# A prologue put in another order ahead of sixteen attention passes: halves, PSUM reads, and a convolution inside the FFN

## The chip, the core and the metric

One core of a Trainium2 chip runs the kernel. Its engines are TensorE (PE, with its weight loads shown apart as PEld), VectorE (DVE), ScalarE (ACT), GpSimd (POOL) and SyncE (SP, which issues the transfers). The metric is the device time of one execution in microseconds; lower is better.

## The reference

The input x is 1024 tokens of 256 features. It is normed, and the result goes through a sparse attention of 32 heads and through a ternary-weight FFN; both are added to x. Cut to what matters here:

```python
xn = layernorm(x)
xr = rms_norm(xn, rms_w)                       # input of the attention
q, k, v = split(xr @ w_qkv)                    # 32 heads of 64
ck = einsum(k + k_pos, kc_w) + kc_b            # blocks of 64 tokens become one key
cv = einsum(v + v_pos, vc_w) + vc_b
comp  = softmax(mask(q @ ck)) @ cv             # compressed attention
local = local_attention(q, k, v)               # window of 128
cw = sigmoid(xr @ w_comb + b_comb)
attn = ((cw0 + cw1) * local + cw2 * comp) @ w_out
ffn = gelu(xn @ ternary(w1).T + b1) @ ternary(w2).T + b2
return x + attn + ffn
```

Everything is 32-bit. Where a product has to be exact to fp32, the operands are split into a rounded part (`_h`) and a remainder (`_l`), and TensorE sums two or three products of the fast 32-bit type fp32r.

## The kernel before

The instructions of each engine are written out by hand in one stream per engine, and semaphores order the streams against each other. No scheduler moves anything: an instruction that waits holds back all that stands behind it on its engine.

The program has a prologue and then sixteen passes, one for each **pair** of heads. A pass computes the attention of its pair and, between these steps, projects k, v and q of the next pair (`L439`), builds the next pair's convolution input `kvb` (`L912`), convolves it over 64 positions with `conv_w` (`L457`) and adds its product with `out_w` (`L607`) to the accumulator `acc`. The convolution's result `conv_s` (`L973`) opens the next pass, at the matmul `L617`.

The prologue, in the order of the code: load x into `acc` in four transfers; statistics of the eight 128-token tiles (`L875`, `L878`), two square roots on ScalarE (`L716`), scaled tiles `xr` (`L892`); 16 transposes on TensorE (`L431`) into the two-bank `ring`; each transposed block is read twice from PSUM, into `xr_T` and into the rounded `xr_h` (`L720`, `L721`, `L918`, `L919`), and the remainder `xr_l` is the difference of the two, tokens 0 to 511 on DVE (`L924`) and 512 to 1023 on POOL (`L350`). The second norm `xc` is computed by DVE (`L927`). Then the projections k, v, q of pair 0 (`L439`), the gate logits g (`L486`, plain fp32 with `xr_T`), the transposes of `xc` mixed with pair 0's convolution in four pieces of 32 matmuls, the turned v (`L448`), the rounding of the FFN weights (DVE `L954`, `L955`, then ACT `L752`), and the FFN in two halves of 512 tokens: eight blocks h (`L509`), each followed by a gelu on ACT (`L762`), a rounded copy (`L765` or `L982`) and a remainder (`L985`), then two output blocks f (`L522`). After the second half TensorE computes the first scores of pair 0 (`L542`), DVE masks them (`L1010`) and ACT exponentiates them (`L779`).

POOL computes the remainders of the projection weights (`L314`), the masks and other constants (`L321` to `L344`), its half of `xr_l`, half of pair 0's `kvb` (`L366`), the bias of `acc` (`L377`) and the second pair's weight split. `conv_w` slot 1 lies over the early buffers `raw` and `g_h`, `g_l`, so that pair 1's 4 MB of weights may only be loaded once the FFN is done:

```python
sp.wait_ge(filled[1], pro("f1_1") // 2 + 1)
load_conv(1, 1)
```

## Time and profile before

| what | us |
|---|---|
| median of 3 runs | 581.70 (581.46 to 582.97) |
| the profiled execution's own time | 580.68 |
| its span in the trace | 579.0 |
| PE busy | 531.0 (92%) |
| DVE busy | 395.4 (68%) |
| ACT busy | 296.9 (51%) |
| POOL busy | 175.8 (30%) |
| transfers | 82.65 MB, mean 143 GB/s |

Times of rows are counted from the start of the span. The profiled execution took 1.68 us more than its span, and 1.02 us less than the median. Busy time is an average over parts that have different limits, so the prologue (up to about 85 us) and the passes behind it have to be read apart. A row of the timeline merges equal instructions that follow each other; what stands in brackets at its end is how long the engine had been idle before it and who ended that.

### The profile page before, as it was taken

Reading aid. Unit: us, or ns where it says so; the run is one execution under the profiler, and the core shown is the slowest. Engines: PE = TensorE matmul, PEld = TensorE weight load, DVE = VectorE, ACT = ScalarE, POOL = GpSimd, SP = SyncE. Lnnn points to the kernel's source line nnn. Section 1 sums busy time; section 2 is a strip of 40 time slices with the busy share of each in tenths; the row PEclk is TensorE's granted clock in tenths of the full one; section 3 lists DMA queues with packets and bytes.
Section 4 is the critical chain, followed back from the end, with each engine's and each line's share of the span. In section 5 each row is a group of like instructions: output and inputs, shape, how many; then the busy total and the mean of one; then the engine's idle time right before and its main releaser. Section 6 shows DMA issues by size and latency. Waiting matters only on the chain.

```text
span 579.0 us, 21264 instructions
## 1 busy us (share of the span) xinstructions
PE 531.0 (92%) x8966; PEld 403.7 (70%) x8966; DVE 395.4 (68%) x1258; ACT 296.9 (51%) x860; POOL 175.8 (30%) x236
## 2 busy tenths in 40 slices
PE   4687998899999999999999999999999999999965
PEld 4475885767677777777677767676777777776744
DVE  6866757485767767585858585868576675858563
ACT  1527636545464727274654555554646373636452
POOL 6691002415050414222232324140505142322131
PEclk9699999999999999999999999999999999999979
DMA  7900019361524435260708080716243342600002
GB/s 293 354 31 1 2 27 424 162 267 65 218 115 160 173 108 222 69 264 16 316 3 329 4 326 6 283 50 233 99 186 147 137 195 80 252 12 2 3 2 74
DMA packets 19679, 82.65 MB, mean 143 GB/s; under 512 B 4736, under 2 KB 8960, under 8 KB 11008
## 3 DMA queue, kind: packets, MB, share of 16 engines
q1 hardware_dynamic: 19584, 81.29, 35.9%
q8 instruction: 71, 1.16, 0.8%
q14 instruction: 24, 0.20, 0.1%
HBM read 80.24 MB, written 1.05 MB: 140 GB/s over the span
## 4 chain that ended last, share of the span: by engine, by line
PE 40%; DVE 39%; issue 11%; ACT 8%; DMA 1%; SPq 0%; DVEq 0%; ACTq 0%
DVE kvb L912 13%; PE bank L607 11%; PE bank L574 9%; PE bank L457 6%; DVE s_neg L1010 5%; ACT turned_o L795 4%; PE bank L564 4%; PE bank L542 3%; PE bank L597 2%; DVE acc L1047 2%; DVE turned_o L1052 2%; PE bank L586 2%; PE bank L439 1%; DVE c_p L1084 1%; DVE c_f L1082 1%
## 5 line engine op out<-in xcount | busy, mean ns | idle before, releaser
L392 POOL TENSOR_TENSOR prob_pad<-prob_pad,rloc 128x384 f32<-128x384 f32 (+1 forms) x128 | 100.4, 800 | 324.3 <-DVE rloc L1041 324.2
L779 ACT ACTIVATE prob_pad<-s_neg,ncol 128x192 f32<-128x192 f32 (+1 forms) x256 | 111.9, 438 | 52.7 <-DVE ncol L1010 51.2
L795 ACT COPY turned_o<-bank 128x512 f32<-128x512 f32 (+1 forms) x128 | 65.0, 560 | 65.0 <-PE bank L564 64.9
L439 PE MATMUL bank<-xr_h,pw_h 128*128 128x512 f32 x192 | 82.3, 429 | 9.9 <-ACT v_T L701 4.5
L912 DVE TENSOR_TENSOR kvb<-bank,pos_T 64x512 f32<-64x512 f32 x124 | 85.2, 687 | 3.7 <-PE bank L439 0.5
L1047 DVE TENSOR_TENSOR acc<-acc,bank 128x512 f32<-128x512 f32 x64 | 44.0, 688 | 56.0 <-PE bank L607 55.8
L1010 DVE CUSTOM_DVE_ANT_0 s_neg<-bank,mask_l 128x192 f32<-128x192 f32 (+1 forms) x256 | 75.0, 344 | 5.1 <-PE bank L542 1.6
L439 PE MATMUL bank<-xr_l,pw_h 128*128 128x512 f32 x192 | 75.9, 395 | 0.0
L439 PE MATMUL bank<-xr_h,pw_l 128*128 128x512 f32 x192 | 75.6, 394 | 0.0
L457 PE MATMUL bank<-conv_w,kvb 128*32 128x64 f32 x4096 | 70.7, 221 | 1.3 <-issue 1.3
L607 PE MATMUL bank<-out_w,turned_o 128*128 128x256 f32 x256 | 63.8, 392 | 3.2 <-DVE turned_o L1052 3.2
L457 PEld LDWEIGHTS bank<-conv_w,kvb 128*32 128x32 f32 x4096 | 60.3, 110 | 9.2 <-issue 5.9
L607 PEld LDWEIGHTS bank<-out_w,turned_o 128*128 128x128 f32 x256 | 46.0, 189 | 16.4 <-DVE turned_o L1052 8.7
L439 PEld LDWEIGHTS bank<-xr_h,pw_h 128*128 128x128 f32 x192 | 36.4, 190 | 22.9 <-ACT v_T L701 6.6
L779 ACT ACTIVATION_READ_ACCUMULATOR prob_pad<-s_neg,ncol 128x1 f32 x256 | 47.9, 187 | 0.0
L564 PEld LDWEIGHTS bank<-ident,prob_pad 64*128 64x128 f32 x960 | 34.9, 138 | 17.5 <-issue 14.8
L564 PE MATMUL bank<-ident,prob_pad 64*128 64x64 f32 x960 | 43.0, 228 | 2.2 <-POOL prob_pad L392 2.2
L439 PEld LDWEIGHTS bank<-xr_l,pw_h 128*128 128x128 f32 x192 | 36.3, 189 | 8.6
L1052 DVE COPY turned_o<-bank 128x512 f32<-128x512 f32 x32 | 22.1, 692 | 29.5 <-PE bank L574 18.1
L439 PEld LDWEIGHTS bank<-xr_h,pw_l 128*128 128x128 f32 x192 | 36.7, 191 | 5.7
L574 PE MATMUL bank<-turned_o,kqv 128*64 128x128 f32 x480 | 34.3, 285 | 2.7 <-ACT turned_o L795 1.7
L574 PE MATMUL bank<-turned_o,v_tok 128*64 128x128 f32 x480 | 33.3, 279 | 1.1
(156 smaller groups left out, 772.4 us busy)
## 6 DMA issues: line engine op xcount, KB each, us to landing
conv_w<-in_conv_dram SPq DMA_DIRECT2D x64, 1024.0 KB, 9.3
proj_w<-in_proj_dram SPq DMA_DIRECT2D x16, 384.0 KB, 3.7
raw<-in_w_dram SPq DMA_DIRECT2D x2, 1024.0 KB, 10.8
out_w<-in_L_attn_w_out_dram SPq DMA_DIRECT2D x16, 128.0 KB, 2.1
acc<-in_L_attn_inp_dram SPq DMA_DIRECT2D x4, 256.0 KB, 3.5
pos_T<-in_pos_dram SPq DMA_DIRECT2D x1, 1024.0 KB, 7.7
out_dram<-acc SPq DMA_DIRECT2D x4, 256.0 KB, 2.2
conv_b<-in_bias_dram SPq DMA_DIRECT2D x16, 16.0 KB, 12.1
```

Source lines behind the costliest of these rows:

```text
L392: pool.tensor_tensor(out=prob[:, b % 4, :, lo:KW], in0=prob[:, b % 4, :, lo:KW], in1=rloc[:, b].unsqueeze(2).broadcast_to([P, 2, KW - lo]) ...
L439: last = pe.matmul(ps[:], w[:, kt, j, :], x[:, kt, half * 512:half * 512 + 512], start=(n == 0), stop=(n == len(parts) - 1))
L457: last = pe.matmul(p_conv[g:g + 32, 0:64], kvb[:, t, 32 * kv:32 * kv + 32], conv_w[slot][:, t, 64 * kv:64 * kv + 64], start=(t < 2), stop= ...
L564: last = pe.transpose(p_pt[sub][:, n:n + 64], prob_pad[q, f:f + P], ident[q, q])
L574: last = pe.matmul(p_o[64 * h:64 * h + 64, (b % 4) * P:(b % 4 + 1) * P].rearrange("p (s n) -> p s n", s=2), v_tok[s][:, b - 1 + c, 64 * h: ...
L607: last = pe.matmul(ps[:, m * DIM:(m + 1) * DIM], o_T[:, half, c:c + P], out_w[s][:], start=True, stop=True)
L779: act.activation(prob[:, b % 4, h, lo:KW], s_neg[:, b % 2, h, lo:KW], ACT.Exp, bias=ncol[:, b, h:h + 1], scale=-1.0, accum_out=lsum[:, b, ...
L795: act.copy(turned_o[:, 0, sub, lo:], p_pt[sub][:, lo:]).then_inc(pt_evac, 1)
L912: dve.tensor_tensor(out=kvb[r, :, c:c + NB // 2], in0=ps[r, :].rearrange("p (n t) -> p t n", t=CBS), in1=pos, op=ALU.add).then_inc(bd2_rea ...
L1010: ins = dve.tensor_tensor_reduce(out=s_neg[:, b % 2, h, lo:KW], in0=p_sim[h][:, (b % 2) * 256 + lo:(b % 2) * 256 + KW], in1=mask_l[:, 1 if ...
L1047: dve.tensor_tensor(out=a, in0=a, in1=ring[j % 2][:], op=ALU.add).then_inc(emptied[j % 2], 1)
L1052: dve.tensor_copy(o_T[:, half], p_o[:]).then_inc(o_evac, 1)
```

## The change

The prologue is rebuilt; the text of a pass stays as it is, but for the transfers of the first pass, the instruction `load_table(Exp)` that stood in the loop, and a wait for `pos_T`.

- The norm is computed by halves of four tiles, and PE transposes a half when its four tiles are there. The transposes go to four banks that are free at this point (`xq`), not through the ring.
- ACT writes `xr_h` from PSUM, and DVE computes `xr_l` from PSUM in one instruction. `xr_T` is gone. POOL has no share in it, and its `pw_l` waits until DVE has written all `xr`.
- POOL's masks and constants stand behind the weight split of pair 1.
- The second norm is a scaling of `xr` by the RMS root, on ACT.
- The gate logits are three fp32r products with split `wcomb`, 48 matmuls in the place of 16.
- The rounding of w1 is cut in two; w2's cast stands behind the second gelu.
- Pair 0's convolution stands in the FFN's first half, a quarter behind every second block h.
- Pair 0's first scores stand ahead of the last two output blocks, on PE, DVE and ACT.
- 23 warming matmuls in the place of 18, and 2 and 3 more behind the two halves' transposes.
- Inputs x, rms_w and b1 are laid out on the host so that each partition reads one run. `pos_T` of pair 0 is loaded ahead of the FFN weights and the rest behind conv 0. The convolution weights of pair 2 are loaded after pair 0's convolution, ahead of those of pair 1.

```diff
-WARM = 18
+WARM, WARM_HALF, WARM_SPLIT = 23, 2, 3
@@ SP
-            sp.dma_start(pos_T[:], pos_d).then_inc(pos_in, 16)
+            sp.dma_start(pos_T[:, 0:1], pos_d[:, 0:1]).then_inc(pos0_in, 16)
...
             load_conv(0, 0)
+            sp.dma_start(pos_T[:, 1:], pos_d[:, 1:]).then_inc(pos_in, 16)
...
+            sp.wait_ge(conv_evac, 1)
+            load_conv(2, 0)
+            load_bias(2, 0)
             sp.wait_ge(filled[1], pro("f1_1") // 2 + 1)
             load_conv(1, 1)
@@ POOL
+                if q == 0:
+                    pool.wait_ge(xr_ready, T)
                 split_low(slot, q, 0)
...
-            pool.wait_ge(xr_T_ready, 4)
...
-                pool.tensor_tensor(out=xr_l[:, kt, 512:1024], in0=xr_T[:, kt, 512:1024], in1=xr_h[:, kt, 512:1024],
-                                   op=ALU.subtract).then_inc(x_split[1], 1)
@@ PE
+            for half in range(2):
+                pe.wait_ge(xr_ready, 4 * half + 4)
+                for kt in range(KT):
+                    tr4([xr[:, 4 * half + j, kt * P:kt * P + P] for j in range(4)])(xq[2 * half + kt]).then_inc(xt_done, 1)
+                warm(WARM_SPLIT if half else WARM_HALF)
...
+                        parts = [(x, w, kt) for kt in range(KT) for x, w in ((xr_h, wc_h), (xr_h, wc_l), (xr_l, wc_h))]
...
+                    if g == 0 and ft % 4 == 0:
+                        pe.wait_ge(wt_ready, 1 + ft // 4)
                     item_pro(f"h{g}_{ft}", f)
+                    if g == 0 and ft % 2 == 1:
...
+                        m = ft // 2
+                        last = conv(0, 16 * m, 16 * m + 16)
...
+                if g == 1:
...
+                    sims(0, 0, 0)
@@ ACT
+                    act.activation(xr_h[:, kt, 512 * half:512 * half + 512], xq[n][:], ACT.Copy,
+                                   scale=rms_c[:, kt:kt + 1]).then_inc(xh_ready, 1)
...
+            def layer_normed(b):
+                act.activation(xc[:, b], xr[:, b], ACT.Copy, scale=stat[:, 5, b:b + 1]).then_inc(xn_ready, 1)
...
+                    if n == 1:
+                        cast(2, w2_T[:], w2_s)
@@ DVE
+            link(bn_stats(0, 4))
+            var_eps(0)
+            last = bn_stats(4, 6)
+            mean_square(0)
+            link(bn_stats(6, 8))
+            var_eps(1)
+            both_scales(0)
+            normed(0)
+            normed(1)
+            mean_square(1)
+            normed(2)
+            normed(3)
+            both_scales(1)
+            for b in range(4, T):
+                normed(b)
...
+                    dve.scalar_tensor_tensor(out=xr_l[:, kt, c], in0=xq[n_q][:], scalar=rms_c[:, kt:kt + 1], in1=xr_h[:, kt, c],
+                                             op0=ALU.mult, op1=ALU.subtract).then_inc(x_split[half], 1)
...
+            ternary(0, w1_s[:, :, 0:512])
...
+            xn_low(0, 0)
+            xn_low(0, 1)
+            ternary(0, w1_s[:, :, 512:1024])
+            xn_low(1, 0)
+            xn_low(1, 1)
...
+                    conv_out(0, 0, 0)
+                else:
+                    dve.wait_ge(consts, 4)
+                    scores(0, 0)
+                    scores(0, 1)
```

How TensorE's stream stands from the gate logits to the first block h, before. `wcomb,xr_T` are the gate logits, `conv_w,kvb` quarters of pair 0's convolution, `ident,xr_xn` the transposes of the second norm, `ident,v_T` the turned v:

```order
L486 MATMUL bank<-wcomb,xr_T 128x96 x16
L457 MATMUL bank<-conv_w,kvb 32x64 x32
L431 MATMUL bank<-ident,xr_xn 128x128 x8
L457 MATMUL bank<-conv_w,kvb 32x64 x32
L431 MATMUL bank<-ident,xr_xn 128x128 x8
L457 MATMUL bank<-conv_w,kvb 32x64 x32
L448 MATMUL bank<-ident,v_T 128x64 x16
L457 MATMUL bank<-conv_w,kvb 32x64 x32
L509 MATMUL bank<-xn_h,w_T 128x512
```

The same place now, from the last gate product to the first quarter of the convolution (new line numbers: 517 gate, 440 transposes, 457 v, 533 blocks h, 466 convolution):

```order
L517 MATMUL bank<-wc_h,xr_l 128x96
L440 MATMUL bank<-ident,xr_xn 128x128 x16
L457 MATMUL bank<-ident,v_T 128x64 x16
L533 MATMUL bank<-xn_h,w_T 128x512
L533 MATMUL bank<-xn_l,w_T 128x512
L533 MATMUL bank<-xn_h,w_T 128x512
L533 MATMUL bank<-xn_l,w_T 128x512
L533 MATMUL bank<-xn_h,w_T 128x512
L533 MATMUL bank<-xn_l,w_T 128x512
L533 MATMUL bank<-xn_h,w_T 128x512
L533 MATMUL bank<-xn_l,w_T 128x512
L466 MATMUL bank<-conv_w,kvb 32x64 x32
```

All four quarters of the convolution moved from between the transposes to behind the blocks h1, h3, h5 and h7.

POOL's stream ahead of its share of `xr_l`, before; the rows are the last of the constants (`ck_bd`, `cv_f`, `cv_bd`, `pc_T` are zeroed buffers), then `xr_l` and the build of `kvb`:

```order
L338 AFFINE_SELECT block_m<-block_m 32x128 x6
L341 MEMSET ck_bd 128x32
L342 MEMSET cv_f 128x128
L343 CAST cv_bd<-cv_f 128x128
L344 CAST pc_T<-cv_f 128x1024
L350 TENSOR_TENSOR xr_l<-xr_T,xr_h 128x512 x2
L366 TENSOR_TENSOR kvb<-k_T,pos_T 64x64x8 x2
```

And now, between the same split of the projection weights and the same build:

```order
L319 CAST pw_h<-proj_w 128x384 x2
L323 TENSOR_TENSOR pw_l<-proj_w,pw_h 128x384 x2
L331 CAST wc_h<-wcomb 128x192
L333 TENSOR_TENSOR wc_l<-wcomb,wc_h 128x192
L348 TENSOR_TENSOR kvb<-k_T,pos_T 64x64x8 x2
L348 TENSOR_TENSOR kvb<-v_T,pos_T 64x64x8 x2
```

The constants are gone from here, and `xr_l` is no longer POOL's; the split of `wcomb` has come in.

## Rows read from the trace of the kernel before

**Rows 1.** The page, part 5, one group of the whole span.

```profile
L457 PE MATMUL bank<-conv_w,kvb 128*32 128x64 f32 x4096 | 70.7, 221 | 1.3 <-issue 1.3
```

**Rows 2.** Windows of 1 us: engines' busy time, then granted clock, DMA share, GB/s.

```profile
12.00:13.00 1.00, 0.00 (x0) 0.00 (x0) 1.00 (x3) 0.00 (x0) 0.88 (x3) 0.55 0.93 393
25.00:26.00 1.00, 1.00 (x4) 0.81 (x3) 1.00 (x4) 0.35 (x1) 0.04 (x1) 0.62 1.03 434
```

**Rows 3.** Timeline of PE, prologue: start us, length us, what, xcount [idle before].

```profile
22.72 0.76 PE L439 MATMUL bank<-xr_h,pw_h 128*128 128x512 f32 x1 [3.81 <-issue]
...
34.84 3.71 PE L486 MATMUL bank<-wcomb,xr_T 128*128 128x96 f32 x32
...
39.51 1.09 PE L431 MATMUL bank<-ident,xr_xn 128*128 128x128 f32 x8
...
49.07 0.50 PE L509 MATMUL bank<-xn_h,w_T 128*128 128x512 f32 x1 [1.42 <-ACT w_T L752]
...
53.62 0.50 PE L509 MATMUL bank<-xn_h,w_T 128*128 128x512 f32 x1
...
54.65 0.39 PE L509 MATMUL bank<-xn_h,w_T 128*128 128x512 f32 x1
...
58.78 0.28 PE L522 MATMUL bank<-w_T,g_h 128*128 128x256 f32 x1
...
67.10 0.40 PE L509 MATMUL bank<-xn_h,w_T 128*128 128x512 f32 x1
...
84.25 0.77 PE L542 MATMUL bank<-k_T,q_T 64*64 64x128 f32 x16
84.95 0.29 PE L617 MATMUL bank<-sel,conv_s 128*64 128x16 f32 x4
```

**Rows 4.** DVE L892: durations ns min/median/max, first and last start.

```profile
L892 DVE TENSOR_SCALAR xr_xn<-acc,mv,stat x8: 395/513/1147, 10.5 to 14.3; 128x256 f32<-128x256 f32 x8
```

**Rows 5.** Timeline of DVE in the prologue.

```profile
3.55 1.43 DVE L875 BATCH_NORM_STATS2 bn<-acc 128x6 f32<-128x256 f32 x4 [3.55 <-DMA acc<-in_L_attn_inp_dram]
...
7.66 0.64 DVE L878 BATCH_NORM_AGGREGATE mv<-bn 128x2 f32<-128x6 f32 x8
...
20.48 2.13 DVE L924 TENSOR_TENSOR xr_l<-xr_T,xr_h 128x512 fp32r<-128x512 f32 x2
...
47.26 1.28 DVE L954 TENSOR_SCALAR raw<-raw,wstat 128x2048 f32<-128x2048 f32 x1
...
53.11 0.69 DVE L985 TENSOR_TENSOR g_l<-s_neg,g_h 128x512 fp32r<-128x512 f32 x1 [2.30 <-ACT g_h L765]
```

**Rows 6.** Timeline of ACT in the prologue.

```profile
47.10 1.91 ACT L752 ACTIVATE w_T<-raw 128x2048 fp32r<-128x2048 f32 x1
...
53.60 0.69 ACT L762 ACTIVATE v_T<-bank,b_c 128x512 f32<-128x512 f32 x1
54.32 0.62 ACT L765 CAST g_h<-v_T 128x512 fp32r<-128x512 f32 x1
...
85.91 1.28 ACT L779 ACT_TABLE_LOAD   x1 [9.61 <-issue]
```

**Rows 7.** Timeline of POOL in the prologue.

```profile
10.30 2.10 POOL L314 TENSOR_TENSOR pw_l<-proj_w,pw_h 128x384 fp32r<-128x384 f32 x2
...
22.05 3.00 POOL L350 TENSOR_TENSOR xr_l<-xr_T,xr_h 128x512 fp32r<-128x512 f32 x2
```

**Rows 8.** Timeline of PE in pair 0's pass.

```profile
105.07 1.10 PE L457 MATMUL bank<-conv_w,kvb 128*32 128x64 f32 x64 [0.62 <-issue]
...
119.27 0.29 PE L617 MATMUL bank<-sel,conv_s 128*64 128x16 f32 x4
```

**Rows 9.** Timeline of PE in pair 1's pass.

```profile
136.62 1.10 PE L457 MATMUL bank<-conv_w,kvb 128*32 128x64 f32 x64
...
149.91 0.29 PE L617 MATMUL bank<-sel,conv_s 128*64 128x16 f32 x4
```

**Rows 10.** Window of 2 us in pair 0's pass, columns as in rows 2.

```profile
94.00:96.00 2.00, 1.69 (x18) 1.11 (x17) 1.91 (x4) 1.37 (x5) 0.00 (x0) 1.00 0.94 397
```

More of the change, by code:

```diff
@@ L543, in sims, with warm @@
                     last.then_inc(sim_done, 1)
+            pe.wait_ge(consts, 2)
+            def warm(n):
+                for _ in range(n):
+                    pe.matmul(p_pt[1][:, 0:P], ident[:], ident[:], start=True, stop=True)
+            warm(WARM)
+            for half in range(2):
[3 more added lines that the diff above has]
+                warm(WARM_SPLIT if half else WARM_HALF)
@@ new lines, in _ @@
+            pe.wait_ge(w_split, 4)
+            for half in range(2):
+                pe.wait_ge(x_split[half], KT)
+                item_pro(f"k{half}", project(1, half))
+            for half in range(2):
+                item_pro(f"v{half}", project(2, half))
+            for half in range(2):
+                item_pro(f"q{half}", project(0, half))
+            pe.wait_ge(wsum, 2)
+            pe.matmul(p_pt[1][:, 0:2], ones[:], wstat[:, 0:2], start=True, stop=True).then_inc(wtot, 1)
+            pe.wait_ge(comb_split, 2)
@@ new lines, in _, with f @@
+            for g in range(2):
+                def f(ps, g=g):
+                    for j in range(4):
+                        parts = [(x, w, kt) for kt in range(KT) for x, w in ((xr_h, wc_h), (xr_h, wc_l), (xr_l, wc_h))]
+                        for n, (x, w, kt) in enumerate(parts):
+                            last = pe.matmul(ps[:, j * 96:(j + 1) * 96], x[:, kt, (4 * g + j) * P:(4 * g + j + 1) * P], w[:, kt],
+                                             start=(n == 0), stop=(n == len(parts) - 1))
+                    return last
+                item_pro(f"g{g}", f)
@@ L745, in _, with cast @@
             take("t0", 0, item_pro("t0")).then_inc(emptied[0], 1)
-            for n_w, (w_T, w_s) in enumerate(((w1_T, w1_s), (w2_T, w2_s))):
-                act.wait_ge(wq_ready, n_w + 1)
-                if n_w == 0:
-                    act.wait_ge(filled[1], pro("xn3") // 2 + 1)
-                else:
-                    act.wait_ge(filled[1], pro("g1") // 2 + 1)
-                act.activation(w_T[:], w_s, ACT.Copy, bias=-ROUND).then_inc(wt_ready, 1)
-            act.wait_ge(small_in, 64)
+            def cast(n, w_T, w_s):
+                act.wait_ge(wq_ready, n + 1)
+                act.activation(w_T, w_s, ACT.Copy, bias=-ROUND).then_inc(wt_ready, 1)
+            act.wait_ge(filled[1], pro("xn3") // 2 + 1)
+            for n in range(2):
+                cast(n, w1_T[:, :, 512 * n:512 * n + 512], w1_s[:, :, 512 * n:512 * n + 512])
+            act.wait_ge(small_in, 48)
             act.wait_ge(bd_ready, 4)
@@ L844, in pair @@
                     exps(p + 1, 1)
+            load_table(ACT.Exp)
             act.wait_ge(consts, 4)
@@ L891, in _, with bn_stats, col @@
[L891 to L892 removed]
+            def bn_stats(b0, b1):
+                for b in range(b0, b1):
+                    if b % 2 == 0:
+                        dve.wait_ge(x_in[b // 2], 16)
+                    last = dve.bn_stats(out=bn[:, b], in_=acc[:, b])
+                return last
+            def col(n, h):
+                return stat[:, n, 4 * h:4 * h + 4]
```

349 lines of the change are left out of this document (159 added, 190 removed).

## The prediction

> **What bounds the kernel now.** I read the page first, then the granted clock in windows, then each engine's timeline, and last the passes of pair 0 and pair 1 against each other. TensorE is busy 92% of the span, but not in the prologue: the first projection starts only at 22.72, and the marker of a new pass (`L617`) first comes at 84.95 [rows 3]. The reader should see four gaps. First, TensorE waits for `xr_l`: POOL ends `pw_l` at 12.40 (10.30 + 2.10), does constants, and starts its half of `xr_l` at 22.05, ending at 25.05 [rows 7]. DVE's half runs 20.48 to 22.61 [rows 5], and TensorE starts on it. Second, the granted clock falls to its lower level, 1.2 of 2.4 GHz, after the warming matmuls end (0.55 on average in the microsecond from 12), and is back only in the microsecond from 25 (0.62) [rows 2]; the idle engine had little but transposes in between. Third, 10.5 us lie between the last gate product (38.55) and the first block h (49.07), filled by 4.4 us of convolution, transposes and waits, the last one, 1.42, for the cast of w1 [rows 3]. Fourth, pair 0's pass takes 34.32 (84.95 to 119.27), pair 1's 30.64 (119.27 to 149.91) [rows 3, 8, 9]; the table load for exp, 1.28, stands there at 85.91 on ACT [rows 6].
>
> I therefore build the new prologue forward from landed x to `L617`, with durations of rows, and keep the start times of the old one for comparison.
>
> **Part A, to the first projection: 22.72 becomes 16.7.** The statistics of the first four tiles end at 4.98; the last end just before 7.66, the eight aggregates take 0.64 [rows 5], and the eight small operations with two roots behind them take the 2.2 us from 8.30 to 10.50, where scaling starts [rows 4, 5]. Now these small operations run once for each half, the first half's in the gaps of the landing x. Undisturbed, a scaled tile costs 0.40 (least of eight; the median 0.51 was taken beside POOL's `pw_l`, which now waits) [rows 4, 7]. Both halves' small operations, one of them ahead of tiles 2 and 3, put the first half's last tile at 12.1 and the second's at 14.1. Transposes take 0.55 for four at the upper clock (1.09 for eight) [rows 3]. ACT rounds each block in about 0.7, as its 512-column gelu does (0.69) [rows 6], and DVE subtracts in 0.7 to 1.06 (0.69 alone, 2.13 for two beside POOL) [rows 5]. The first half's `xr_l` is done at 15.7, POOL's `pw_l` at 14.1 + 2.1 = 16.2 [rows 7]; with 0.5 for their contention k0 starts at 16.7. Gain 6.0. The second half's remainder is done at 17.6, before k0's six matmuls end at 18.1.
>
> The new table load for gelu stands ahead of these casts. The load's row is 1.28 [rows 6], and after the second root (11.4) ACT is free at 12.9, when the first transposes have just ended. The Trainium skill, "ScalarE: Activation LUTs", section What ACT_TABLE_LOAD costs, says that each switch costs 2.66 us with its drain; by that page the first cast would be 1.2 us later and k0 about 0.8 later, while the trace has only the load itself on the engine.
>
> **Part B, projections and gates: gain 1.5.** Before, 15.8 us (22.72 to 38.55) [rows 3]. Now 36 products at the upper clock, about 0.25 each with the waits for ring banks between them, end at 25.1, since the absolute sums on ACT are interleaved so that k and v are still taken within a block's time. Then the gates: before, 16 fp32 products, each two rows, 3.71 for 32 [rows 3], so 0.116 a row. Now 48 fp32r products of 96 columns, each with a load of 128 columns. The bounds: 0.116 each, as one such row (5.6 us), and 0.232, as a whole fp32 product of this shape (11.1). I take the lower, since both fp32r shapes in the trace take one row per product. That is 1.9 us more than before. The gates end at 31.0.
>
> The Trainium skill, "TensorE: Matmul & The Clock Gate", section Back-to-back issue gap, states some 81 ns for a load with a product of 128 columns. By that page the 48 would take 3.9 us, and the sum would end 1.7 us lower.
>
> **Part C, to the first block h: gain 2.9.** Before, 10.5 us. Now there is no convolution here (4 x 1.10 by the price in rows 9): two transposed blocks in turn, each 0.55, rounded on ACT, subtracted on DVE (0.69) [rows 3, 5]. Between the second and third remainder DVE rounds half of w1, two passes at about 0.7 (half of 1.28 for 2048 columns) [rows 5], so the fourth remainder ends at 36.3; turned v to 37.0, its copy to 37.6, half the cast of w1 (half of 1.91) [rows 6] to 38.65. Second norm on ACT: eight tiles at some 0.4 between q0 and the gates' end, hidden; if the gates were at the page's price it would begin to show.
>
> **Part D, first FFN half: loss 1.9.** Before, 18.03 (49.07 to 67.10) [rows 3]. The bound of a pair of blocks was ACT: two gelus and a copy, 0.69 + 0.62 + 0.69, 2.0 [rows 6]. With a convolution quarter TensorE needs 1.03 (53.62 to 54.65 [rows 3]) + 0.95 + 1.10 = 3.1 for it, and becomes the bound: 4 x 3.05 = 12.2 to the first block f, at 50.85. W2's cast, 1.91, now lies behind the second gelu, in TensorE's convolution. Blocks f then take 7.7 (the old 8.3 less the wait for the last remainder, ready at 52). Next half at 58.55: 19.9 us.
>
> **Part E, second half: gain 0.7.** Before, 17.85 (67.10 to 84.95) [rows 3], the last 0.70 being the scores (84.25 to 84.95). They move ahead of the f blocks, where TensorE waited anyway for the last remainders. `L617` stands at 75.65.
>
> **Part F, pair 0's pass: gain 3.7.** Scores' exponentials and the table load now lie beside the f blocks, so ACT and DVE enter the pass as in pair 1. At the second convolution quarter pair 0 is at +20.12, pair 1 at +17.35 (105.07 - 84.95, 136.62 - 119.27); 0.62 of the difference is a wait that the profile leaves at "issue" [rows 8, 9]. The whole span has 1.3 us of these for this line [rows 1]. They fall where two convolution loads keep the transfers near full (0.94, 397 GB/s) [rows 10]; pair 2's weights are now loaded before. I take the whole 34.32 - 30.64 = 3.68. The new order puts pair 1's 4 MB behind nothing: at 397 GB/s some 10.6 us and 1 us of start, against TensorE's need at about +12.6. A margin of 1 us.
>
> **The sum.** 6.0 + 1.5 + 2.9 - 1.9 + 0.7 + 3.7 = 12.9. POOL's bias, weight split and 9.65 us of constants now lie beside DVE's remainders in parts C and D, and a two-input operation there takes up to 1.06 for 0.69 [rows 5]. Four to eight of them on the path are 0.4 to 3; most of part D is covered by TensorE, so I deduct 0.9. **Gain 12.0**: the profiled execution's own 580.68 becomes 568.7 and the median, 1.02 above it, 569.7.
>
> **The rivals.** (1) Gates dear: at 0.232 each another 5.5 us on the path, gain 6.5, 575.2; half-way, 572.5. For it: no fp32r product under 256 columns is in the trace. Against: rows of fp32r cost by their columns in the shapes seen. Chance 0.17. (2) Pair 0 keeps its length: the early exponentials save nothing because the pass is held by pair 1's weights or by instruction waits: gain 8.3, 573.4. For it: the 1 us margin. Against: steady passes reload 4 MB without waiting. Chance 0.12. (3) The gain is larger, 14 to 16 (566.7): x lands earlier, gates cheap. Chance 0.08. (4) Slower: TensorE's clock stays at 1.2 GHz from the first projection into the FFN, as it did for 13 us before, since blocks and quarters are now cut smaller with waits between. There are 42 us of TensorE work from 16.7 to 58.55, some 30 of it busy; at the lower level each us of it costs one more, and from 12 us of such work on the gain is gone. For all of it: 18 slower, near 600. Against: before, the clock rose 3 us into the projections and stayed there through the gaps of up to 1.4 us behind them [rows 2, 3]. Chance 0.03. (5) The prologue's gain meets a stall as long in the passes, no change: only the shared transfers could do it, and they have slack. Chance 0.02.
>
> **How the numbers follow.** The forecast (gain 10 to 14, 567.7 to 571.7) has 0.58. Below 566.5 I leave 0.07; above 574, which takes in rival 2 and half of rival 1, 0.12. Two kernels 0.3% apart can barely be told from each other here, 1.7 us. Faster by more: 0.95; within: 0.02; slower: 0.03.
>
> **What would show it.** First projection near 16.7 with the granted clock at the upper level; gates' 48 rows in 5.6 us; first block h at 38.6; TensorE nearly without idle time from h0 to the next half, at 58.5; no table load behind `L617` near 75.6; pair 0's pass near 30.6 us without a wait at the convolution. The prediction is wrong if the clock falls between the halves' transposes, if the gates take 8 us or more, or if pair 0's first convolution quarter waits for its weights.

## The result, and the profile after

The changed kernel takes 577.83 us, median of 6 runs (575.26 to 579.75), against 582.71 for the kernel before on the same chip: ratio 0.9918, 95% interval 0.9893 to 0.9944. It is faster, by 4.9 us (0.8%) and not by the 12.0 forecast, and lies above the range. The profiled run is the fastest of the six (575.26, span 573.5); the other five lie at 577.8 to 579.8, with a mean granted clock of 0.970 to 0.973 against its 0.979.

PE's timeline of the changed kernel, up to the first block h; the line numbers have moved (`L448` projection, `L517` gates, `L440` transposes of the norm, `L457` turned v, `L533` block h, `L466` convolution, `L638` start of a pass):

```profile
15.28 0.50 PE L448 MATMUL bank<-xr_h,pw_h 128*128 128x512 f32 x1 [0.41 <-POOL pw_l L323]
...
24.11 0.50 PE L448 MATMUL bank<-xr_h,pw_h 128*128 128x512 f32 x1 [1.73 <-DVE v_T L956]
...
26.73 0.38 PE L510 MATMUL bank<-wstat,ones 128*128 128x2 f32 x2 [0.95 <-DVE wstat L994]
26.97 0.29 PE L517 MATMUL bank<-wc_h,xr_h 128*128 128x96 f32 x1
27.10 0.28 PE L517 MATMUL bank<-wc_l,xr_h 128*128 128x96 f32 x1
...
31.09 0.41 PE L517 MATMUL bank<-wc_h,xr_h 128*128 128x96 f32 x1
31.30 0.41 PE L517 MATMUL bank<-wc_l,xr_h 128*128 128x96 f32 x1
...
33.65 1.97 PE L440 MATMUL bank<-ident,xr_xn 128*128 128x128 f32 x8
...
40.56 1.11 PE L457 MATMUL bank<-ident,v_T 64*128 64x64 f32 x16 [1.94 <-DVE xn_l L1009]
43.27 0.79 PE L533 MATMUL bank<-xn_h,w_T 128*128 128x512 f32 x1 [1.60 <-ACT w_T L778]
```

The first projection starts 7.4 us earlier than in [rows 3], so the new front end works. Then TensorE waits for DVE twice, and from 31 on a gate product starts every 0.21 us, no longer every 0.11. The windows of 1 us show why. The first number behind POOL's entry is the granted clock: it falls to 0.50 (1.2 GHz) and comes back at 48.

```profile
30.00:31.00 1.00, 1.00 (x11) 1.00 (x11) 0.00 (x0) 1.00 (x3) 0.00 (x0) 0.96 0.20 74
31.00:32.00 1.00, 1.00 (x7) 1.00 (x6) 0.00 (x0) 0.94 (x3) 0.00 (x0) 0.50 0.01 2
...
47.00:48.00 1.00, 1.00 (x41) 1.00 (x44) 0.83 (x2) 0.91 (x2) 0.86 (x2) 0.51 0.00 0
48.00:49.00 1.00, 1.00 (x38) 0.85 (x31) 0.96 (x2) 1.00 (x1) 0.45 (x3) 1.00 0.07 16
```

The wait before q1 comes from DVE. Before the change, DVE's half of the build of `kvb` read the projection straight from its PSUM bank, here beside POOL's half (29.20 to 34.85):

```profile
31.15 1.41 DVE L912 TENSOR_TENSOR kvb<-bank,pos_T 64x512 f32<-64x512 f32 x2 [0.51 <-PE bank L439]
```

Now it copies the bank first and builds from the copy in SBUF. The list of the change does not name this, and the forecast had no term for it. The same work in the changed kernel, DVE first and then POOL:

```profile
19.16 4.17 DVE L969 TENSOR_TENSOR kvb<-k_T,pos_T 64x512 f32<-64x512 f32 x2
23.36 0.69 DVE L956 COPY v_T<-bank 128x512 f32<-128x512 f32 x1
24.08 2.33 DVE L969 TENSOR_TENSOR kvb<-v_T,pos_T 64x512 f32<-64x512 f32 x2
```

```profile
20.51 3.98 POOL L348 TENSOR_TENSOR kvb<-v_T,pos_T 64x512 f32<-64x512 f32 x2
```

Further on, PE again:

```profile
65.43 0.40 PE L533 MATMUL bank<-xn_h,w_T 128*128 128x512 f32 x1
...
82.58 0.29 PE L638 MATMUL bank<-sel,conv_s 128*64 128x16 f32 x4
...
96.42 1.10 PE L466 MATMUL bank<-conv_w,kvb 128*32 128x64 f32 x64 [1.09 <-issue]
...
114.21 0.29 PE L638 MATMUL bank<-sel,conv_s 128*64 128x16 f32 x4
```

The pass of pair 0 takes 31.63 (34.32 before [rows 3, 8]), every later one 30.64, and 1.09 of it is a wait in front of the first convolution quarter that the profile leaves at "issue".

### The profile page after: what moved, and what is told of

Its sections match the earlier page's. It is cut to its first block, busy times and chain, and to the rows that moved or that the text cites. A ratio compares the mean times of both kernels' runs of the same rounds, so it can differ in the third digit from the quotient of the medians.

```text
span 573.5 us, 21341 instructions
## 1 busy us (share of the span) xinstructions
PE 536.7 (94%) x9002; PEld 410.7 (72%) x9002; DVE 391.0 (68%) x1257; ACT 299.8 (52%) x865; POOL 176.5 (31%) x236
## 4 chain that ended last, share of the span: by engine, by line
PE 46%; DVE 37%; issue 8%; ACT 7%; DMA 1%; POOL 0%; DVEq 0%; ACTq 0%; POOLq 0%
DVE kvb L969 14%; PE bank L628 11%; PE bank L595 9%; PE bank L466 6%; DVE s_neg L1038 5%; ACT turned_o L827 4%; PE bank L585 4%; PE bank L533 3%; PE bank L487 3%; PE bank L561 3%; PE bank L618 2%; DVE turned_o L1112 2%; DVE acc L1107 2%; PE bank L607 2%; PE bank L517 1%
## 5 line engine op out<-in xcount | busy, mean ns | idle before, releaser
L448 PE MATMUL bank<-xr_h,pw_h 128*128 128x512 f32 x192 | 81.4, 424 | 6.7 <-ACT v_T L719 4.5
L969 DVE TENSOR_TENSOR kvb<-bank,pos_T 64x512 f32<-64x512 f32 x120 | 82.4, 687 | 2.8
L448 PE MATMUL bank<-xr_l,pw_h 128*128 128x512 f32 x192 | 75.3, 392 | 0.0
L448 PE MATMUL bank<-xr_h,pw_l 128*128 128x512 f32 x192 | 75.1, 391 | 0.0
L466 PE MATMUL bank<-conv_w,kvb 128*32 128x64 f32 x4096 | 70.9, 221 | 1.1 <-issue 1.1
L466 PEld LDWEIGHTS bank<-conv_w,kvb 128*32 128x32 f32 x4096 | 60.6, 110 | 10.2 <-issue 7.0
L448 PEld LDWEIGHTS bank<-xr_h,pw_h 128*128 128x128 f32 x192 | 36.1, 188 | 18.8 <-ACT v_T L719 6.6
L448 PEld LDWEIGHTS bank<-xr_l,pw_h 128*128 128x128 f32 x192 | 36.0, 188 | 8.4
L448 PEld LDWEIGHTS bank<-xr_h,pw_l 128*128 128x128 f32 x192 | 36.2, 189 | 5.6
```

The lines of the kernel that those rows point to most:

```text
L448: last = pe.matmul(ps[:], w[:, kt, j, :], x[:, kt, half * 512:half * 512 + 512], start=(n == 0), stop=(n == len(parts) - 1))
L466: last = pe.matmul(p_conv[g:g + 32, 0:64], kvb[:, t, 32 * kv:32 * kv + 32], conv_w[slot][:, t, 64 * kv:64 * kv + 64], start=(t < 2), stop= ...
L969: dve.tensor_tensor(out=kvb[r, :, c:c + NB // 2], in0=ps[r, :].rearrange("p (n t) -> p t n", t=CBS), in1=pos, op=ALU.add).then_inc(bd2_rea ...
```

## The experiments

The theories for the 7 us that were missing against the forecast were: the granted clock (A: TensorE's idle stretches bring it down; B: the narrow gate products do), DVE's build from SBUF, the order of DVE's and ACT's work ahead of block h, and pair 0's wait (weights, or instructions). The rival to all of them is that the parts were simply mis-sized at the upper clock. Ratios are to the kernel before on the same chip. The intervals are about 0.3% to either side, so where only 1 us is at stake the profile decides. The letters in the expectations are those of each run's own text.

**Build from PSUM.**

```diff
+                if name in ("k1", "v1"):
+                    build(0, int(name == "v1"), 1, ps)
                 take(name, 0, ps).then_inc(emptied[1], 1)
-                if name in ("k1", "v1"):
-                    dve.wait_ge(emptied[1], pro(name) // 2 + 1)
-                    build(0, int(name == "v1"), 1, (k_T[0] if name == "k1" else v_T)[:, 512:1024])
```

> DVE adds the positions to k1 and v1 from the PSUM bank, as before the change, and not from the copy in SBUF; all else is as in the changed kernel. Theory A (two operands from SBUF beside POOL's build are what stretches it, and the idle TensorE in front of q1 is what makes the clock fall at 31): the two builds take 1.4 to 2.4 us each pair and not 4.17, q1 starts at about 22.5 to 23 in place of 24.1, the granted clock stays at its upper level through the gates and the transposed blocks, block h starts near 39.5 in place of 43.3, and the time is 4 to 5 us lower. Theory B (the clock falls for the gates' narrow products): the builds shorten as well and q1 comes 1.5 us earlier, but the clock falls at about 4 us into the gates as it does now; the time is 1 to 1.5 us lower. Theory C (the builds are not contended, the wait is for something else): no change.

574.16 us, ratio 0.9849 (0.9817 to 0.9881), below the changed kernel's interval. On DVE, with POOL's builds still beside it (17.80 to 23.5):

```profile
18.62 1.41 DVE L969 TENSOR_TENSOR kvb<-bank,pos_T 64x512 f32<-64x512 f32 x2 [2.54 <-PE bank L448]
...
22.52 1.41 DVE L969 TENSOR_TENSOR kvb<-bank,pos_T 64x512 f32<-64x512 f32 x2 [1.76 <-PE bank L448]
```

Two for 1.41, not 4.17: the build's price is settled. Theory C falls. The clock still fell, in the window from 30 (0.76), as B says. That does not speak against A: the copies now stand behind the builds, so TensorE still waited 0.96 before v1 and 0.84 before q1, and q1 started at 24.70 and not at 22.5 to 23. From the first projection to the transposes it took 17.36 (15.43 to 32.79), 1.0 less than in the changed kernel. `L638` came at 81.88, 0.7 earlier; the median is 3.7 lower, which is more than this profile shows of the edit.

**Thin gates.** This leaves the low parts of x and of the combined weight out of the gate logits.

```diff
-for x, w in ((xr_h, wc_h), (xr_h, wc_l), (xr_l, wc_h))]
+for x, w in ((xr_h, wc_h),)]
```

> Of the gates' 48 products only the 16 of the high parts are left; this leaves the low parts of x and of the combined weight out of the gate logits. Theory B (narrow products bring the clock down): with 1.8 us of them in place of 6.6 the clock does not fall before the transposed blocks; block h starts near 38.5, the time is 5 us lower. Theory A (the idle stretches at 22.4 and 25.8 bring it down): the clock falls at 31 all the same, now in the transposed blocks, and comes back at 48 or so; the gates save 3.6 to 4.5 us of their 6.6, the time is 2 to 3.5 us lower. That the gates' products are dear in themselves, 0.111 us each, would give 3.6 at the upper clock in both.

572.33 us, ratio 0.9816 (0.9785 to 0.9848). The window shows the fall all the same, now behind an idle stretch of 1.28 in front of the transposes:

```profile
29.00:30.00 1.00, 0.07 (x1) 0.00 (x0) 0.66 (x2) 1.00 (x4) 0.00 (x0) 1.00 0.55 204
30.00:31.00 1.00, 0.66 (x3) 0.66 (x4) 0.00 (x0) 0.29 (x1) 0.55 (x1) 0.65 0.18 65
```

So many narrow products are not needed for a fall. The time is 5.5 lower, as B had it, but the fall came where A had it, so neither stands as put. Unforeseen: pair 0's wait was gone, and its pass took 30.69.

**Fill the idle stretches around q1** with products of the identity in a free bank.

```diff
             for half in range(2):
                 item_pro(f"q{half}", project(0, half))
+                fill(7 if half else 13)
```

> TensorE multiplies the identity by itself in a free bank in the two idle stretches: 13 times between q0 and q1 (idle 1.73 now), 7 times between q1 and the sum for the weights' scales (idle 0.95 now). Theory A: the clock no longer falls at 31, block h starts 2.5 to 3.5 us earlier, and the time is 3 to 4 us lower, without a shorter build. Theory B: the clock falls at the same place, 4 us into the gates, and the time is within 0.5 us of the changed kernel's (or up to 0.5 above it, where the fill is longer than the gap).

575.73 us, ratio 0.9877 (0.9847 to 0.9907), inconclusive by time. A product is two rows of 0.11, so the fills took 4.4 us, more than the gaps. But in the profile the clock stayed up through all 48 gate products (28.21 to 33.6) and the transposes, and fell only at 41.3, behind 3.04 us of idle time before turned v:

```profile
30.00:31.00 1.00, 1.00 (x11) 1.00 (x11) 0.27 (x1) 0.00 (x0) 0.00 (x0) 1.00 0.12 46
...
41.00:42.00 1.00, 0.35 (x12) 0.21 (x7) 0.61 (x1) 0.64 (x2) 0.92 (x2) 0.65 0.00 0
```

B as put does not fit that. Block h came at 42.95, hardly earlier: with the clock up, DVE and ACT are the chain there.

**Fill the gaps behind the gates.**

```diff
+                    if kt:
+                        fill(3)
                     item_pro(f"xn{2 * kt + half}", ...
+            fill(9)
             v_back()
+            fill(7)
```

> The same filling products stand in the gaps behind the gates: 3 ahead of each of the two last transposed blocks (idle 0.6 and 0.2), 9 ahead of turned v (idle 1.9), 7 ahead of the first block h (idle 1.6). The fall at 31 lies ahead of them and stays under both theories. If TensorE's idle time behind the gates is what keeps the clock down until 48, it comes back 3 to 8 us earlier, and the time is 1.5 to 3 us lower; if the clock stays down for a time that does not depend on it, it comes back at 48 again and the time is within 0.5 us.

576.74 us, ratio 0.9888 (0.9848 to 0.9927), inconclusive by time, since the fill of 9 stood behind the wait and not in it. The clock fell at 29.0 and came back in the window from 39 (0.89), no longer at 48: TensorE's work there seems to bring it back sooner. Block h to the next half took 20.08 (48.26 to 68.34) at the upper clock.

**POOL's build after DVE's.**

```diff
+            pool.wait_ge(bd2_ready, 4)
             pool.wait_ge(emptied[0], pro("k0") // 2 + 1)
```

> POOL begins its half of adding the positions only when DVE has ended both of its builds (they are needed at the first convolution quarter alone, 17 us later). DVE still reads two operands from SBUF. If it is POOL beside it that stretches DVE's build (4.17 us for two), each pair of builds takes about 1.4 us now, as it does from PSUM, and q1 starts near 22.5. If two operands from SBUF are slow in themselves, the build stays near 2.3 to 4 us and q1 near 24. The time is 1 to 3.5 us under the changed kernel's in the first case and within 0.7 us in the second. POOL's later work (b2, weights' split, constants) begins where it does now, since it waits for the second norm at 32.

577.61 us, ratio 0.9903 (0.9875 to 0.9932), no gain. DVE's two builds from SBUF with no POOL beside them:

```profile
19.11 2.22 DVE L970 TENSOR_TENSOR kvb<-k_T,pos_T 64x512 f32<-64x512 f32 x2
```

The form costs 0.8 over PSUM (2.22 against 1.41) and POOL beside it 2.0 more (4.17). q1 no longer waited, but POOL's build now lay beside DVE's two small sums (1.40 us, 0.23 before) and the weights' rounding, and TensorE waited 1.97 for the sums: the collision had only moved. The Trainium skill, "GPSIMD Engine Reference", section Specifications, says that GpSimd shares its SBUF interface with VectorE, with contention where a DVE instruction has two SBUF inputs; by that rule the trace agrees.

**Weights' rounding beside the gates, cast before the copy of v.**

```diff
             ternary(0, w1_s[:, :, 0:512])
+            ternary(0, w1_s[:, :, 512:1024])
+            ternary(1, w2_s)
             ps = item_pro("g1")
...
+            cast(0, w1_T[:, :, 0:512], w1_s[:, :, 0:512])
             take("t0", 0, item_pro("t0")).then_inc(emptied[0], 1)
```

> DVE does all of the ternary rounding of the weights in its idle time beside the gates (idle 4.8 us there now; 1.5 + 2.6 us are moved into it), and ACT casts the first half of w1 ahead of its copy of turned v. Theory of the order (block h waits for a chain on DVE and ACT, whatever the clock): the last transposed block is subtracted at 38.5 in place of 40.4, turned v starts near 38.7, block h near 40.5 in place of 43.3; the time is 2.5 to 3 us lower. Theory of the clock alone (TensorE at 1.2 GHz sets the pace there): block h starts at most 1 us earlier. The clock falls at about 31 under both.

575.55 us, ratio 0.9864 (0.9839 to 0.9888), just below the changed kernel's interval. From the gates' end to block h it took 7.97 (36.08 to 44.05) and not 9.62, all at the lower clock. The order is a cause of its own. Block h itself came later than in the changed kernel (44.05 against 43.27), since in this execution the clock was also low from 12.3 to 16 and fell again at 29.8.

**Pair 2's projection weights sooner.**

```diff
+            sp.wait_ge(filled[1], RING0 // 2 - 4)
+            load_proj(2, 0)
             sp.wait_ge(filled[1], pro("f1_1") // 2 + 1)
             load_conv(1, 1)
```

> Pair 2's projection weights (0.38 MB) are loaded before pair 1's convolution weights and not right behind them, where both share the queues. If TensorE's 1.09 us of waiting before pair 0's first convolution quarter is for pair 1's weights to land, they land about 0.9 us sooner (0.38 MB at 420 GB/s), the wait falls to 0 to 0.3 us and the pass takes 30.7 to 30.9 in place of 31.63. If the wait is for TensorE's own instructions, it stays at 0.6 to 1.1 us and the pass near 31.6.

One run, 579.1. The wait was still 0.85, the pass 31.41, and the last piece landed 12.1 us behind its issue (12.3 in the changed kernel). The weights' theory had the wait at 0 to 0.3, so it does not stand; the instructions' theory had 0.6 to 1.1, and the wait fits it. The run shows something else: its prologue is the changed kernel's, yet its clock fell at 28.2 (window from 28: 0.59) and was back only at 52, and block h came at 46.62 and not 43.27, `L638` at 86.30 and not 82.58. That is what the changed kernel's own slower runs look like by their mean clock, and it is 3.7 us.

**All together.** Builds from PSUM, rounding and cast as above, projection weights sooner, and:

```diff
             for half in range(2):
+                fill(3)
                 item_pro(f"q{half}", project(0, half))
...
+                    if kt:
+                        fill(2)
+            fill(6)
             v_back()
+            fill(3)
```

> All together: builds from PSUM, the ternary rounding beside the gates, the projection weights sooner, and filling products only in the gaps that are left (3 before each of q0 and q1, 2 before each of the last two transposed blocks, 6 before turned v, 3 before the first block h; each is two rows of about 0.11 us at the upper clock). If the three causes add up (1.5 for the builds, 2.5 for the clock, 2.5 to 3 for the order, 0.9 for the weights), the clock stays up from the start, block h starts near 38 and the median is 568 to 570, about what was forecast for the change. If they overlap (the clock's loss was hidden in the chain's waits), 571 to 573. If the fills come on top of the work instead of into gaps, above 573.

574.14 us, ratio 0.9843 (0.9819 to 0.9867): the third of the expected cases, fills on top of the work. The fill before turned v again stood behind its wait, ran at the lower clock and took 2.90; w2's rounding, now ahead of the gates' copy, met POOL (2.34 for a pass of 1.23) and held the second transposed block by 2.00.

**Fewer instructions.**

```diff
-WARM, WARM_HALF, WARM_SPLIT = 23, 2, 3
+WARM, WARM_HALF, WARM_SPLIT = 7, 2, 3
...
-            warm(WARM)
+            for _ in range(WARM):
+                pe.matmul(p_pt[1][:, 0:3 * P].rearrange("p (a n) -> p a n", a=3), ident[:],
+                          ident[:].unsqueeze(1).broadcast_to([P, 3, P]), start=True, stop=True)
```

> The 23 warming products of 128 columns become 7 of 384 columns: about the same time on TensorE, but 64 instructions fewer in its stream, as in the kernel with thin gates. Theory of the instruction packets (a packet of TensorE's own instructions, 16 KB, comes while pair 1's convolution weights are landing and holds up the one engine's share of them): the packet moves from 9 us behind the weights' first issue to 13 or so, the last piece lands 10.8 us behind its issue and not 12.3, and pair 0's pass takes 30.7 in place of 31.6 to 31.8. Theory of the transfers' rate alone (4.2 and 0.4 MB take 13.6 us however they are cut): the pass stays at 31.6. The time is 1 us lower under the first, the same under the second.

574.83 us, ratio 0.9850 (0.9825 to 0.9876). First the changed kernel: the transfers' queues in the microsecond from 91.5 (kind, packets, MB, share of 16 engines), then how long pair 1's four pieces took to land.

```profile
q8 instruction: 1, 0.02, 5.9%
```

```profile
DMA to landing us min/median/max: 5.0/8.1/12.3
```

The same two views of this kernel, the first in the microsecond from 95.5:

```profile
q8 instruction: 1, 0.02, 7.5%
```

```profile
DMA to landing us min/median/max: 4.7/7.8/10.8
```

By its kind the packet holds instructions, and that 64 fewer of TensorE's move it says whose. In the changed kernel it comes 9 us behind the weights' first issue (82.68), in the midst of them; here 13 behind (82.66), when they have landed. The quarter starts without a wait (95.22) and the pass takes 30.67. So it is in all 17 profiles of changed kernels: in the eleven with a packet 5 to 10 us behind the issue the last piece takes 12.1 to 12.6 us and the pass 31.4 to 31.9; in the six with none before 13, 10.8 to 10.9 and 30.7. The edit left the rest of the prologue as long as it was (`L638` at 82.56 and 82.58) and moved the packet, and pass and landing went as foreseen: with that, it is shown for pair 0. The pass explains 1 us of this run's 3; the rest goes with a higher mean clock (0.976 to 0.979) at the same code, and nothing here shows that to be the edit's.

**Build and order together, w2's rounding left where it was.**

```diff
             ternary(0, w1_s[:, :, 0:512])
+            ternary(0, w1_s[:, :, 512:1024])
             ps = item_pro("g1")
```

> The builds from PSUM, the second half of w1 rounded beside the gates, and the first half's cast ahead of the copy of turned v; w2's rounding stays behind turned v, and there are no filling products. The clock is expected to fall near 30, as it did with each of the two alone. If build and order add up (3.7 and 2.3 us against the changed kernel by the medians), block h starts near 40.5 and the median is 571.5 to 572.5. If each only shortens the same wait, it is 573.5 to 574.5.

570.92 us, ratio 0.9785 (0.9762 to 0.9807), below the 571.5 to 572.5 expected: by the medians they add up, and the clock helped. Block h came at 39.13, since in this execution the clock was low before the projections (12.2 to 15.7) and then stayed up through the gates to 39.5:

```profile
37.68 0.71 PE L457 MATMUL bank<-ident,v_T 64*128 64x64 f32 x16 [1.56 <-DVE xn_l L1007]
39.13 0.47 PE L533 MATMUL bank<-xn_h,w_T 128*128 128x512 f32 x1 [0.74 <-ACT v_tok L723]
```

From the gates' end to block h: 6.80 (32.33 to 39.13).

**The same with fills in the gaps and a shorter stream.**

```diff
             for half in range(2):
+                if half:
+                    fill(4)               # one product of 512 columns, before v1 and before q1
...
+            fill(4)                       # ahead of the wait
             for b in range(2):
                 pe.wait_ge(emptied[b], pro(f"t{b}") // 2)
             v_back()
+            fill(2)
```

> The kernel before this one in the list with filling products in the gaps alone (512 columns before v1 and q1 and before the wait for turned v's banks, 256 before the last two transposed blocks and the first block h), and the warming in 6 products of 512 columns, so that TensorE's stream is 56 instructions shorter. If the clock's fall costs what the windows say (half of TensorE's work between 30 and 47), the clock stays at its upper level through the gates and the median is 569 to 570.5, with pair 0's pass at 30.7. If the clock falls all the same, 571 to 572.5; if the fills are in the way, no lower than without them.

568.84 us, ratio 0.9747 (0.9724 to 0.9769), a little below the case in which the clock stays up. Pair 0's pass took 30.67. But the clock fell at 30.6 once more, with TensorE all but fully busy since 15.63 (0.91 in the window from 20, else 1.00), and came back at 37.4:

```profile
30.00:31.00 1.00, 1.00 (x10) 1.00 (x9) 0.37 (x1) 1.00 (x4) 0.00 (x0) 0.80 0.06 17
...
37.00:38.00 1.00, 1.00 (x8) 0.82 (x7) 0.26 (x1) 0.59 (x1) 0.92 (x3) 0.78 0.00 0
```

Theory A alone falls with this: there was next to no idle time, and nothing but gate products from 26.44 to the fall.

**Convolution back.** In the changed kernel, its quarters again between the transposed blocks and around turned v.

```diff
+                conv(0, 16 * kt, 16 * kt + 16)
                 for half in range(2):
                     item_pro(f"xn{2 * kt + half}", ...
+            conv(0, 32, 48)
...
             v_back()
+            conv(0, 48, CBS).then_inc(conv_done, 1)
```

> Pair 0's convolution goes back to where it was, its quarters between the transposed blocks and on both sides of turned v; all else as changed. By the forecast's sum the move was worth 4.4 us in front of block h against 2.1 to 3.1 in the first FFN half, so undoing it costs 1.3 to 2.3. Rival: the quarters had filled TensorE's waits there (0.6, 0.2, 1.9, 1.6 us) and keep it busy, so undoing costs nothing or gains: the quarters hide in 4.3 us of waits, the clock comes back before 44 in place of 48, block h starts at 45 to 46 in place of 43.3 and the first FFN half takes 18 in place of 22.2, and the time is 0.5 to 2 us lower.

575.29 us, ratio 0.9858 (0.9835 to 0.9880). `L638` stands at 80.87 and not 82.58: in the prologue, undoing the move gained 1.7, as the rival said. Block h is later (45.27), but the clock was back at 38.1, and the first FFN half took 18.44 (45.27 to 63.71) in place of 22.16. The profiled execution as a whole is no shorter for it (575.38 against 575.26): pair 3's pass took 32.22 in place of 30.63, with a wait that the profile leaves at "issue".

```profile
191.75 0.54 PE L487 MATMUL bank<-kqv 64*64 64x192 f32 x4 [1.06 <-issue]
```

The kernel that builds from PSUM has the same at that place (0.50, pass 31.67), the changed kernel has not. Nothing here shows what these waits are.

**Gates mixed with q1**, in the best kernel so far and in the changed one alone: 12 gate products behind q0, then each product of q1 with two of the gates.

```diff
+            for part in gp[0:12]:
+                gate(0, part)
+            for n, (w, x, kt) in enumerate(qp):
+                last = pe.matmul(ring[1][:], w[:, kt, 0, :], x[:, kt, 512:1024], start=(n == 0), stop=(n == 5))
+                for part in gp[12 + 2 * n:14 + 2 * n]:
+                    last = gate(0, part)
```

> The best kernel so far (builds from PSUM, order, filling products, shorter stream), with the first half of the gates not behind q1 but mixed with it: 12 gate products behind q0, then each of q1's six 512-column products with two gate products behind it. The work is the same. If a stretch of nothing but 96-column products is what brings the clock down near 30, only 24 of them stand alone now, 2.7 us, and the clock stays up into the transposed blocks; the fall at 30.6 to 37.4 (some 6.8 us at half speed, about 2.5 to 3 us on the path) goes, block h starts near 38.5 and the median is 566 to 567. If the clock falls whatever stands there, it falls within 2 us of 30.6 and the median is 568.5 to 569.5.

570.77 us, ratio 0.9802 (0.9776 to 0.9828), 1.9 above the kernel that it starts from, where up to 2.8 below was expected. Gate products now wait for the copy of q0 (0.78) and the rest of them for q1's (0.23), and in the profiled run (its slowest, 573.74) the clock fell at 26.6.

> The same mixing in the changed kernel alone. TensorE's idle 1.73 us before q1 (for DVE's build) takes up to 1.3 us of gate products. By the density theory the clock stays up past 31 and the median is 573 to 575; if the clock falls all the same near 30, only the idle time is used: 576 to 577.

572.25 us, ratio 0.9824 (0.9795 to 0.9853), 0.8 below the lowest that was expected. In the profile the clock stays up through gates and transposes to 38.7:

```profile
30.00:31.00 1.00, 1.00 (x11) 1.00 (x11) 0.19 (x1) 0.00 (x0) 0.88 (x1) 1.00 0.15 52
...
38.00:39.00 1.00, 0.62 (x16) 0.48 (x16) 0.34 (x1) 0.38 (x1) 0.92 (x2) 0.87 0.00 0
```

**Convolution back in the best kernel, and with mixed gates too.**

```diff
-            fill(4)
+            conv(0, 32, 48)
             ...
             v_back()
-            fill(2)
+            conv(0, 48, CBS).then_inc(conv_done, 1)
```

> The best kernel so far with pair 0's convolution back between the transposed blocks and around turned v, in place of the filling products there. By the rows of the two profiles the first FFN half then takes 18.4 in place of 20.0, and the quarters (4 x 1.1) take the place of 3.3 us of fills and waits: the time is 0.5 us lower, between 1 lower and 0.5 higher. By the forecast's sum it is 1.3 to 2.3 higher.

568.73 us, ratio 0.9757 (0.9729 to 0.9785), the same as without: once clock and order are mended, the move is worth nothing either way. Its projections and gates stand in the order of the kernel with the clock's fall at 30.6, but here the fall came at 13.6 (until 17.0) and not again in the prologue, with 5.5 us of gate products alone (27.93 to 33.40):

```profile
13.00:14.00 1.00, 1.00 (x9) 0.72 (x6) 1.00 (x4) 0.99 (x3) 0.00 (x0) 0.80 0.59 172
...
30.00:31.00 1.00, 1.00 (x12) 1.00 (x10) 1.00 (x2) 0.17 (x1) 0.00 (x0) 1.00 0.22 84
```

> Mixed gates and the convolution back, together. If both theories hold, it is the fastest: 565.5 to 567. If only one does, it equals that one.

570.3 us, ratio 0.9792 (0.9758 to 0.9825): it equals the mixed kernel without the move, and is not the fastest. The clock was low from 32.1 to 35.6.

## Why the prediction was right in direction and wrong in size

**Part A (16.7).** The start was 15.28, 1.4 better. POOL could begin `pw_l` at 13.13, where I had 14.1, and ended it at 15.22; the 0.5 for contention did not come; and the table load was off the path. ACT's next instruction starts right behind the load, and the first cast at 12.37:

```profile
10.97 1.28 ACT L728 ACT_TABLE_LOAD   x1
12.26 0.20 ACT L728 ACTIVATE unused<-unused 128x1 f32<-128x1 f32 x1
12.37 1.25 ACT L742 ACTIVATE xr_h<-bank,rms_c 128x512 fp32r<-128x512 f32 x2
```

The 2.66 us of the Trainium skill, "ScalarE: Activation LUTs", section What ACT_TABLE_LOAD costs, would have put that cast near 13.6; the measurement decides. The clock was up, as foreseen.

**Part B (gain 1.5) failed first.** It lost 2.5 (15.28 to 33.65, 18.37 against 15.8). The step "k and v are still taken within a block's time" looked at ACT's sums and not at DVE: the change had turned DVE's build from a PSUM source into one with two SBUF inputs beside POOL, which I priced at nothing. TensorE's waits for DVE are 1.73 and 0.95 here. Not all of that is the new form: before the change, TensorE waited 0.95 and 0.62 in this part, and with the build back on PSUM 0.96 and 0.84. The sum had hardly any room for them: 36 products at my 0.25 end at 25.7, and I had written 25.1. So some 1.0 of the 2.7 is the new form, and the rest is waiting that the part had before and that I left out. The gates' price was right at the upper clock, 0.111 a product against my 0.116; at the lower one it is 0.213, and 12 of 48 ran there, 1.2 more. The 81 ns of the Trainium skill, "TensorE: Matmul & The Clock Gate", section Back-to-back issue gap, stated for products of 128 columns, would have been too low for these of 96 columns at either level of the clock.

**Part C (gain 2.9)** gained 0.9: 9.62 and not 7.65. Its steps were the right ones, but too short. The fourth remainder came 6.8 behind the gates' end (33.65 to 40.41) where I had 5.3, in it the rounding of half of w1 with 1.8 beside POOL for my 1.4, and from there to block h it took 2.9 where I had 2.35. Of the 2.0, some 0.7 are the lower clock: with mixed gates alone, whose clock stayed up, the part took 8.97 (31.24 to 40.21). With the order mended and the clock up it was 6.80.

**Part D (loss 1.9)** lost 4.1. Its working was right: a period of 3.06 for my 3.05, and 20.03 to 20.08 for my 19.9 in the four profiles that ran this layout at the upper clock (20.04, 41.16 to 61.20, in one). The other 2.1 are the lower clock. But C and D together say that moving the convolution gains, and undoing it gained 1.7 in the prologue: I counted its 4.4 us in front as saved, though putting them back made that part only 1.9 longer (11.52, 33.75 to 45.27, for 9.62). They had mostly lain in waits.

**Part E (0.7)** was right (82.58 - 65.43 = 17.15, forecast 17.1).

**Part F (3.7)** gained 2.7. The early exponentials did what they should: without a packet the pass takes 30.67. The margin of 1 us held in no profile with an instruction packet among the weights: 1.0 of rival 2's 3.7, by a mechanism that it did not name.

**The deduction for contention** of 0.9 was an order too general: I spread it over C and D, and the place that paid most was B.

**The rivals.** Rival 4 was given 0.03. Its mechanism came true in part, for 17 of its 42 us: by the rows 1.2 in B, about 2.1 in D and some 0.7 in C, an estimate of 4.0 together, and more where the fall comes earlier, as in the one run with a fall at 28.2. It is the largest single term that was missing. My reason against it, that before the change the clock had stayed up through gaps of 1.4 us, was no bound for another mix of work. Rival 1's price, 0.232 a product, was wrong at the upper clock; at the lower it is near (0.213).

The terms of the profiled runs, 580.68 to 575.26: +7.4 - 2.5 + 0.9 - 4.1 + 0.7 + 2.7 = 5.1 of 5.4. So the steps that failed are two: TensorE's waits for DVE in B, taken at nothing (2.7), and the clock, taken to stay up from the first projection on (some 4.0). C's chain (1.3 at the upper clock) and F's packet (1.0) come behind them.

**What stays open** is when the clock falls. Seen: it stayed up behind filled stretches in some runs and not in others, came back sooner in the runs with more work behind the gates, and fell behind idle time as well as behind none. Only argued: that a run of 96-column products brings it down. For it stand the profiles in which nothing else was running ahead of the fall; against it, four kernels that had 5.4 to 5.5 us of them alone and no fall (idle stretches filled, all together, build and order, convolution back in the best). With one profile of each kernel, chance and edit can't be told apart here: the same prologue fell at 31.0 in one execution and at 28.2 in another. The Trainium skill, "TensorE: Matmul & The Clock Gate", section What's actually happening, says that the count of slow products at the start varies from run to run with the phase of a free-running window. Two executions of one prologue agree that it varies: in the microsecond from 7, TensorE ran 11 warming products in one and 8 in the other. None shows the phase, and of falls in mid-run that sentence says nothing.

## What to carry to other kernels

When an edit changes where an operand is read from, price the instruction anew, with what runs beside it: here the same two additions took 1.41, 2.22 or 4.17 us. Work that seems to stand in the way may be lying in waits and be what keeps TensorE's clock up, so moving it out has to be weighed against both. Put filling work ahead of a wait, not behind it, and after a gain of a few per cent look at the order on the idle engines before looking for more clock: build and order gave 6.9 of the 9.0 us that the best versions (568.8) have over the changed kernel, by medians, with what the clock gave in it.

## What the runs showed of the hardware that was not expected

- A packet of 16 KB of TensorE's own instructions, in the middle of 4 MB of weights at some 420 GB/s, put off the last piece by 1.2 to 1.8 us (12.1 to 12.6 against 10.8 to 10.9). Sixty-four instructions fewer, far ahead, moved it out of the way.
- TensorE's granted clock fell with the engine busy for 10 us before (30.6), and returned between 3.4 and 23.9 us later.
- Executions of one kernel differ. The changed kernel's other five are 2.5 to 4.5 us longer than the profiled one, at a lower mean clock (0.970 to 0.973 against 0.979); in the one pair of profiles with one prologue the fall came 2.7 earlier and the prologue ended 3.7 later.
